# Gated retention: the exponents of a bank in one matmul, with the running sums of i placed by DMA as rows of the moving operand

## The chip, the cores and the metric

The kernel runs on one core of a Trainium2 chip. The metric is device time in microseconds (us) of one execution, as the median of three runs.

## What is computed

The reference is a decoder of two layers with normalization after each of its six blocks: linear attention, cross attention and an expert FFN, then gated retention, single-head cross attention and a routed expert FFN. The change touches the fourth block only. Its input is x of shape (32, 256, 256): 32 batch rows of 256 tokens. Of the block (16 heads of 16) this matters:

```python
q = rmsnorm(x @ Wq); k = rmsnorm(x @ Wk); v = rmsnorm(x @ Wv)
g = x @ Wg
gt = jax.nn.log_sigmoid(x @ Wgt) / GATE_NORM            # 16.0, one number a head and token
...
bc = jnp.cumsum(g, axis=-1)                             # of gt, within a chunk
decay = jnp.exp(bc[..., :, None] - bc[..., None, :])    # exp(bc_i - bc_j)
A = jnp.einsum('bhnid,bhnjd->bhnij', q, k) * jnp.where(mask, decay, 0.0)
o_intra = jnp.einsum('bhnij,bhnjd->bhnid', A, v)
...
o = rmsnorm(o); o = jax.nn.silu(g) * o
return o @ Wo
```

So for each head and each pair of tokens i, j of a chunk the kernel needs exp(bc_i - bc_j), with bc the running sum of the log decays.

## The kernel before

All six blocks run one after another in one program; each engine has a program of its own, written by hand, and engines wait for each other on semaphores. The order of the work is the order in which the code of an engine is written; there is no scheduler. The gated retention (`gated_retention`, tensors named D_...) takes some 880 us in the middle of the program. It makes one pass per batch row b (B = 32), here called a step: `steps` emits the first step, a hardware loop over b = 1 to 29, and the last two. The kernel uses chunks of 128 tokens, so a batch row has two chunks c (NT = 2).

The engines work on different batch rows at a time. In step b the pair products of row b are made, while the projections, norms and gates of row b + 1 (`nb`) and the output of row b - 1 pass through the same program. The pair work of a row is cut into four units n (RET_U = 4): unit n covers chunk n // 2 and eight of the 16 heads, two PSUM banks of four heads each. For a unit:

- TensorE, `exponents(b, n)`, writes bc_i - bc_j of the eight heads to ps_e. F (bf16) holds the running sums of a chunk, one partition a head, in three bf16 parts on the partition groups 0, 64 and 96, whose sum is the float32 number. Per bank one matmul of 512 columns, with F as weights and nsel (-1 where the partition belongs to the head) as moving operand, gives -bc_j; four matmuls of 128 columns, with sel (1 where it belongs) as weights and F as moving operand, add bc_i head by head.
- ScalarE, `exponential`, writes exp of ps_e to D_dexp; TensorE, `products`, writes q.k to ps_s; VectorE, `attend(b, n)` (att(n) in the text), multiplies the two into D_att; GpSimd, `causal`, sets the upper triangle to 0; TensorE, `values`, multiplies with v.

For row b + 1, F comes from `running_sums` on TensorE (c_bcT in PSUM) and from `split_sums` on VectorE: four operations that cut the sums into their three bf16 parts. The last one raises f_ready, for which TensorE waits at the head of the next step. F may be overwritten only after exponents(b, 3) has read it (e_done).

On GpSimd, `qkv_scale` makes D_rms from the sums of squares of row b + 1; VectorE's `scale_qk` needs it. `decayed` makes D_qd and D_kd of row b + 1 after causal(3). On TensorE `transpose_qd` (L1166) needs D_qd, and `cross` (L1211) needs the state that VectorE's `copy_state` writes after att(3). SP's queue in this stage issues only the loads of the next stage's weights, at its start.

The weights of this stage are loaded in ten transfers (RET_LOADS), on whose semaphore w_loaded TensorE, ScalarE and VectorE wait.

Of the kernel before, what the change touches and what calls it, by code (L numbers as in the profile page):

```python
# [7 lines left out]
F32 = mybir.dt.float32  # L8
BF16 = mybir.dt.bfloat16
I32 = mybir.dt.int32  # L10

P = 128
# [879 lines left out]
def retention_head(p):  # L892

    r, rg, half, e = p // 8, p // 4 % 2, p // 2 % 2, p % 2
    return half * 8 + (2 * r + rg) * 2 + e
# [8 lines left out]
    return order  # L904


RET_LOADS = 10


def retention_weights(nc, ctx):  # L910
    shapes = {"wqk": [P, KD, 2 * D], "wvg": [P, KD, 2 * D], "wgt": [P, KD, RET_H], "wo": [P, KD, D], "upto": [P, P],
              "after": [P, P], "head_mask": [P, 2], "block_mask": [P, P], "sel": [P, RET_H, P], "nsel": [P, RET_H, P]}
    w = {k: ctx.enter_context(nc.sbuf_tensor("D_" + k, shape, BF16 if k in ("sel", "nsel") else F32)) for k, shape in shapes.items()}
    return w, ctx.enter_context(nc.semaphore("D_w_loaded"))


def load_retention_weights(sp, w, w_loaded, i):
    for name in ("wqk", "wvg", "wgt", "wo"):
        sp.dma_start(w[name][:], i["L1_attn_" + name].rearrange("(k p) n -> p k n", p=P)).then_inc(w_loaded, 16)
    for name in ("upto", "after", "head_mask", "block_mask", "sel", "nsel"):  # L920
        sp.dma_start(w[name][:], i[name]).then_inc(w_loaded, 16)


def gated_retention(nc, res, ident, half, eps, w, w_loaded, prefetch):
# [12 lines left out]
    with ExitStack() as ctx:  # L937
# [3 lines left out]
        def psum(name, shape):  # L941
            return ctx.enter_context(nc.psum_tensor("D_" + name, shape, F32))

        wqk, wvg, wgt, wo, upto, after, head_mask, block_mask, sel, nsel = (w[k] for k in (
            "wqk", "wvg", "wgt", "wo",
            "upto",
            "after",
            "head_mask",
            "block_mask",
            "sel",  # L950
            "nsel"))
        st = sb("st", [P, NT, 6])
        mv = sb("mv", [P, NT, 2])
        veps = sb("veps", [P, NT])
# [51 lines left out]
        def sem(name):  # L1006
            return ctx.enter_context(nc.semaphore("D_" + name))
# [13 lines left out]
        y_step, y_ready, sg_ready, res_ready = map(sem, "y_step y_ready sg_ready res_ready".split())  # L1021
        msq_ready, rms_ready, kqd_ready, att_ready, oms_ready, orms_ready = map(
            sem, "msq_ready rms_ready kqd_ready att_ready oms_ready orms_ready".split())

        block = ctx.enter_context(nc.Block())

        def steps(engine, body):
# [3 lines left out]
            body(B - 2, prev=True, nxt=True, nxt2=False)  # L1031
            body(B - 1, prev=True, nxt=False, nxt2=False)

        @block.sync
        def _(sp):
            prefetch(sp)
        LOADED = 16 * RET_LOADS

        @block.gpsimd
        def _(pool):  # L1040
# [72 lines left out]
            nc.gpsimd.memset(half32[:], -0.5)  # L1113
            nc.gpsimd.memset(v[:], 0.0)
            nc.gpsimd.memset(ld[:], 0.0).then_inc(set_ready, 1)
            for b in range(2):
                norm_scale(b, False)
                keep_residual(b)
# [6 lines left out]
        def _(pe):  # L1125
# [19 lines left out]

            def running_sums(b):
                pe.wait_ge(ld_ready, b + 1)
                nc.tensor.matmul(c_bc[:, 0:H], upto[:], ld[:, 1, 0, 0:H], start=True, stop=True)
                nc.tensor.matmul(c_bc[:, H:2 * H], after[:], ld[:, 0, 0, 0:H], start=True, stop=True).then_inc(bc_done, 1)
                for c in range(NT):  # L1150
                    last = nc.tensor.matmul(c_bcT[:, c * P:(c + 1) * P], ld[:, c].rearrange("p s h -> p (s h)"), upto[:],
                                            start=True, stop=True)
                last.then_inc(bcT_done, 1)
# [15 lines left out]
            def exponents(b, n):  # L1169
                c, r = n // 2, n % 2  # L1170
                for bank in range(2):
                    pl = r * HT + bank * 4
                    nc.tensor.matmul(ps_e[:, bank], F[:, c], nsel[:, pl:pl + 4], start=True, stop=False)
                    for i in range(4):
                        last = nc.tensor.matmul(ps_e[:, bank, i * P:(i + 1) * P], sel[:, pl + i], F[:, c], start=False, stop=i == 3)  # L1175
                last.then_inc(e_done, 1)

            def products(b, n):
# [59 lines left out]
            def body(b, prev, nxt, nxt2):  # L1238
                nb = b + 1
                pe.wait_ge(f_ready, b + 1)  # L1240
                exponents(b, 0)
                pe.wait_ge(qkT_ready, b * 2 + 2)
                products(b, 0)
                if nxt:
                    transpose_x(nb)
                if prev:
                    pe.wait_ge(qdT_ready, b + 1)
                    transpose_o(b - 1)
                pe.wait_ge(exp_ready, b * U + 1)
                exponents(b, 1)  # L1250
                if nxt:
                    pe.wait_ge(xT_ready, nb + 1)
                    project(nb, 0, wqk, 0, qk_done)
                    pe.wait_ge(dec_ready, b + 1)
                    gates(nb)
                pe.wait_ge(att_raw, b * U + 1)
                products(b, 1)
                pe.wait_ge(qdT_ready, b + 1)
                if prev:
                    pe.wait_ge(o_ready, b)  # L1260
                if nxt:
                    project(nb, 1, wqk, 1, qk_done)
                pe.wait_ge(v_ready, b + 1)
                if prev:
                    pe.wait_ge(oT_ready, b)
                values(b, 0)
                pe.wait_ge(exp_ready, b * U + 2)
                exponents(b, 2)
                if nxt:
                    pe.wait_ge(qk_raw, b * 2 + 3)  # L1270
                    project(nb, 0, wvg, 0, vg_done)
                pe.wait_ge(att_raw, b * U + 2)
                products(b, 2)
                if nxt:
                    pe.wait_ge(qk_raw, b * 2 + 4)
                    project(nb, 1, wvg, 1, vg_done)
                    running_sums(nb)
                values(b, 1)
                if prev:
                    if nxt:  # L1280
                        pe.wait_ge(vg_raw, b * 2 + 3)
                    transpose_y(b - 1)
                pe.wait_ge(exp_ready, b * U + 3)
                exponents(b, 3)
                if prev:
                    project_out(b - 1)
                pe.wait_ge(att_raw, b * U + 3)
                products(b, 3)
                values(b, 2)
                pe.wait_ge(kqd_ready, b + 1)  # L1290
                if prev:
                    pe.wait_ge(res_ready, b)
                elif nxt:
                    pe.wait_ge(vg_raw, b * 2 + 3)
                state_update(b)
                if nxt:
                    pe.wait_ge(vg_raw, b * 2 + 4)
                    transpose_qk(nb, 0, 1)
                cross(b)
                values(b, 3)  # L1300
                if nxt:
                    transpose_qk(nb, 1, 0)
                    pe.wait_ge(qkT_ready, b * 2 + 3)
                    transpose_qd(nb)

            pe.wait_ge(w_loaded, LOADED)
            pe.wait_ge(set_ready, 1)
            transpose_x(0)
            pe.wait_ge(xT_ready, 1)
            project(0, 0, wqk, 0, qk_done)  # L1310
# [142 lines left out]
        def _(dve):  # L1453
# [87 lines left out]
            def add_out(b):  # L1541
                dve.wait_ge(resid_ready, b + 1)
                dve.wait_ge(w_done, b + 1)
                nc.vector.tensor_tensor(res[:, b], res[:, b], ps_f[0][:].rearrange("p (t d) -> p t d", t=NT), ALU.add)\
                    .then_inc(res_ready, 1)

            def body(b, prev, nxt, nxt2):
                nb = b + 1
                attend(b, 0)
                if prev:  # L1550
                    out_sums(b - 1)
                if nxt2:
                    norm_stats(b + 2)
                attend(b, 1)
                if nxt:
                    gate_parts(nb)
                if prev:
                    gated_out(b - 1)
                    dve.wait_ge(y_ready, b)
                silu_twice(b)  # L1560
                if nxt:
                    log_decay(nb)
                dve.wait_ge(av_done, b * U + 1)
                attend(b, 2)
                if nxt2:
                    norm_apply(b + 2)
                if nxt:
                    scale_qk(nb)
                dve.wait_ge(av_done, b * U + 2)
                if prev:  # L1570
                    add_out(b - 1)
                attend(b, 3)
                copy_state(b)
                if nxt:
                    dve.wait_ge(e_done, b * U + 4)
                    split_sums(nb)
                    dve.wait_ge(av_done, b * U + 4)
                    scale_v(nb)

            for b in range(2):  # L1580
                norm_stats(b)
                norm_apply(b)
            dve.wait_ge(set_ready, 1)
            gate_parts(0)
            log_decay(0)
            scale_qk(0)
# [990 lines left out]
```

## Time and profile before

| | |
|---|---|
| median of 3 runs | 2355.95 us (2353.84 to 2357.98) |
| the profiled execution, its own time | 2356.22 us |
| its span, first to last instruction | 2354.5 us |
| granted TensorE clock, mean over the span | 0.967 |
| busy: TensorE, VectorE, ScalarE, GpSimd | 93%, 61%, 47%, 39% |

The profile is of one execution. "Granted clock" is the share of full speed that TensorE's clock had: 1.00 is 2.4 GHz, 0.50 is 1.2 GHz. A matmul's duration in the rows includes its way through the array, so consecutive matmuls overlap; how fast they follow each other is seen from their starts. In brackets behind a row stands the time that its engine was idle before it, and what ended that idle time. PEld is TensorE's weight load, DVE is VectorE, ACT ScalarE, POOL GpSimd.

### The profile page before, as it was taken

Reading aid. Unit: us, or ns where it says so; the run is one execution under the profiler, and the core shown is the slowest. Engines: PE = TensorE matmul, PEld = TensorE weight load, DVE = VectorE, ACT = ScalarE, POOL = GpSimd, SP = SyncE. Lnnn points to the kernel's source line nnn. Section 1 sums busy time; section 2 is a strip of 40 time slices with the busy share of each in tenths; the row PEclk is TensorE's granted clock in tenths of the full one; section 3 lists DMA queues with packets and bytes.
Section 4 is the critical chain, followed back from the end, with each engine's and each line's share of the span. In section 5 each row is a group of like instructions: output and inputs, shape, how many; then the busy total and the mean of one; then the engine's idle time right before and its main releaser. Section 6 shows DMA issues by size and latency. Waiting matters only on the chain. (4 is left out here: it accounts for less than half of the span.)

```text
span 2354.5 us, 61724 instructions
## 1 busy us (share of the span) xinstructions
PE 2183.7 (93%) x24232; PEld 1572.2 (67%) x24232; DVE 1432.3 (61%) x3269; ACT 1111.8 (47%) x2349; POOL 925.9 (39%) x1315
## 2 busy tenths in 40 slices
PE   8899999999999979799999999999998699669996
PEld 6678888888888855556666666666665577446664
DVE  3388888888888847455555555555555478742221
ACT  2334343434343322376666666666665378512221
POOL 2211111111111100156666666666665377623332
PEclk9999999999999989899999999999999799869998
DMA  7400000000000012200000000000000022413330
GB/s 239 131 2 0 0 0 0 0 0 0 0 0 0 1 28 76 63 1 0 0 0 0 0 0 0 0 0 0 0 0 1 1 87 91 143 51 105 105 107 21
DMA packets 48286, 73.79 MB, mean 31 GB/s; under 512 B 5985, under 2 KB 36790, under 8 KB 48232
## 3 DMA queue, kind: packets, MB, share of 16 engines
q1 hardware_dynamic: 45160, 64.99, 8.5%
q0 software_dynamic: 3072, 8.07, 1.1%
q8 instruction: 34, 0.56, 0.1%
q14 instruction: 20, 0.16, 0.0%
HBM read 52.40 MB, written 20.97 MB: 31 GB/s over the span
## 5 line engine op out<-in xcount | busy, mean ns | idle before, releaser
L1514 DVE TENSOR_TENSOR D_att<-D_ps_s,D_dexp 128x1024 f32<-128x1024 f32 x128 | 156.8, 1225 | 191.9 <-PE D_ps_s L1183 153.5
L1084 POOL TENSOR_SCALAR_AFFINE_SELECT D_att<-D_att 128x1024 f32<-128x1024 f32 x128 | 140.2, 1095 | 263.9 <-DVE D_att L1514 263.9
L425 PE MATMUL B_ps_m<-B_wo,B_oT 128*128 128x256 f32 x1024 | 234.5, 382 | 1.2 <-ACT B_oT L543 1.2
L383 PE MATMUL B_ps_m<-B_xT,B_wq 128*128 128x256 f32 x1024 | 229.2, 382 | 0.8 <-ACT B_xT L530 0.8
L383 PEld LDWEIGHTS B_ps_m<-B_xT,B_wq 128*128 128x128 f32 x1024 | 192.2, 190 | 39.5 <-ACT B_kT_group L519 13.1
L425 PEld LDWEIGHTS B_ps_m<-B_wo,B_oT 128*128 128x128 f32 x1024 | 189.6, 190 | 28.4 <-ACT B_oT L543 1.7
L1092 POOL TENSOR_TENSOR D_orms<-D_oms,D_half 128x32 f32<-128x32 f32 x32 | 174.0, 5437 | 2.7
L600 DVE TENSOR_REDUCE B_mx<-B_ps_s 128x8 f32<-128x616 f32 x128 | 101.7, 794 | 105.6 <-PE B_ps_s L403 105.5
L525 ACT ACTIVATE B_qT<-B_ps_m 128x512 f32<-128x512 f32 x128 | 76.4, 597 | 166.2 <-PE B_ps_m L383 166.2
L1183 PE MATMUL D_ps_s<-D_q2T,D_kT 32*128 32x256 f32 x1024 | 146.7, 402 | 0.0
L1332 ACT ACTIVATE D_dexp<-D_ps_e 128x1024 f32<-128x1024 f32 x128 | 131.7, 1029 | 14.9 <-PE D_ps_e L1175 14.6
L617 DVE STREAM_TRANSPOSE B_pT<-B_prob 128x384 f32<-128x384 f32 x256 | 132.8, 557 | 4.4
L513 ACT ACTIVATE B_prob<-B_prob 128x616 f32<-128x616 f32 x128 | 89.2, 725 | 94.5 <-DVE B_prob L602 94.5
L1136 PE MATMUL D_ps_f<-D_wqk,D_xT 128*128 128x512 f32 x256 | 128.0, 624 | 0.8 <-ACT D_xT L1336 0.8
L1136 PE MATMUL D_ps_f<-D_wvg,D_xT 128*128 128x512 f32 x256 | 125.1, 612 | 0.0
L1370 ACT ACTIVATE D_q2T<-D_ps_f,D_head_mask 128x256 f32<-128x256 f32 x128 | 53.8, 472 | 143.5 <-PE D_ps_f L1159 143.5
L1183 PEld LDWEIGHTS D_ps_s<-D_q2T,D_kT 32*128 32x128 f32 x1024 | 90.4, 185 | 43.1 <-issue 34.0
L403 PEld LDWEIGHTS B_ps_s<-B_kT,B_qT 64*32 64x32 f32 x8192 | 93.3, 105 | 32.3 <-issue 30.2
L2337 PE MATMUL H_ps_h<-H_tokT,wi 128*128 128x512 f32 x256 | 113.3, 601 | 1.6 <-ACT H_tokT L2377 1.6
L2349 PE MATMUL H_ps_d<-wo,H_hT 128*128 128x256 f32 x512 | 113.0, 379 | 0.0
L403 PE MATMUL B_ps_s<-B_kT,B_qT 64*32 64x77 f32 x8192 | 107.6, 233 | 4.6 <-issue 2.6
L2349 PEld LDWEIGHTS H_ps_d<-wo,H_hT 128*128 128x128 f32 x512 | 96.7, 190 | 16.3 <-issue 3.8
(316 smaller groups left out, 4765.5 us busy)
## 6 DMA issues: line engine op xcount, KB each, us to landing
A_xT<-in_xT SPq DMA_DIRECT2D x16, 512.0 KB, 4.5
res<-in_x SPq DMA_DIRECT2D x16, 512.0 KB, 4.1
x_d<-res SPq DMA_DIRECT2D x8, 1024.0 KB, 4.5
wi<-in_L_ffn_wi SPq DMA_DIRECT2D x8, 1024.0 KB, 5.0
wo<-in_L_ffn_wo SPq DMA_DIRECT2D x8, 1024.0 KB, 7.5
out<-E_fin SPq DMA_DIRECT2D x7, 1024.0 KB, 7.1
C_wgu<-in_L_ffn_gate_up SPq DMA_DIRECT2D x8, 512.0 KB, 3.6
C_wdn<-in_L_ffn_down_proj SPq DMA_DIRECT2D x8, 256.0 KB, 2.8
```

The source lines that it names most:

```text
L383: last = nc.tensor.matmul(ps_m[:, bank, i * T:(i + 1) * T], wq[:, k, m * P:(m + 1) * P], xT[:, k], start=k == 0, stop=k == KD - 1)
L403: last = nc.tensor.matmul(ps_s[u % 2][q * G:(q + 1) * G, c, col:col + S], qT[rows, r * Q + q, (2 * u + g) * G:(2 * u + g + 1) * G], kT[row ...
L425: last = nc.tensor.matmul(ps_m[:, bank, 0:D], oT[:, q, r, t * P:(t + 1) * P], wo[:, r * Q + q], start=q + r == 0, stop=q + r == Q)
L617: last = nc.vector.transpose(pT[:, :, c, 2 * u:2 * u + 2].rearrange("p a g r j -> p (g r) a j"), prob[:, u, c].rearrange("p h (a j) -> p h ...
L1084: nc.gpsimd.affine_select(out=att[:, n % 2], in_=att[:, n % 2], compare_op=ALU.is_ge, fill=0.0, base=0, pattern=[[0, HT], [1, P]], channel ...
L1092: nc.gpsimd.tensor_tensor(orms[:], oms[:], half32[:], ALU.pow).then_inc(orms_ready, 1)
L1136: last = nc.tensor.matmul(ps_f[bank][:], xT[:, k, t * P:(t + 1) * P], w[:, k], start=k == 0, stop=k == KD - 1)
L1183: last = nc.tensor.matmul(ps_s[:, bank, hf * T:(hf + 1) * T], kT[rows, c, hf], q2T[rows, c, hf].rearrange("p e i -> p (e i)"), start=True, ...
L1332: nc.scalar.activation(dexp[:, n % 2], ps_e[:].rearrange("p a n -> p (a n)"), ACT.Exp).then_inc(exp_ready, 1)
L1514: nc.vector.tensor_tensor(att[:, n % 2].rearrange("p h i -> p (h i)"), ps_s[:].rearrange("p a n -> p (a n)"), dexp[:, n % 2], ALU.mult).th ...
L2337: last = nc.tensor.matmul(ps_h[m % 2][:], wi[:, u, k, m * P:(m + 1) * P], tokT[:, k], start=k == 0, stop=k == KD - 1)
L2349: last = nc.tensor.matmul(ps_d[t // 2][:, t % 2], hT[:, m, t * P:(t + 1) * P], wo[:, u, m], start=m == 0, stop=m == MI - 1)
```

## The change

One bank's exponents become one matmul of 512 columns, with F as weights and a new moving operand `picks` of shape [128, 16, 2, 128] (partition, head, chunk, i; bf16). It holds -1 on the partitions of a head, as nsel did, and on partitions 32, 33 and 34 the three parts of bc_i of that head. F holds 1 on the same three partitions: a memset writes 16.0 to one partition of `ld`, whose running sum with `upto` (1/16) is 1. Three DMAs from SP's queue, within SBUF, place the rows: each takes 16 partitions of F, 512 bytes each (8 KB), to one partition of picks. They are issued in every step after f_ready, and TensorE waits for them (`rows_in`) ahead of the step's first exponents. To let the heads stand in F in the order of their positions, the columns of Wgt are reordered, and the two small running sums undo this with a strided view. picks replaces sel and nsel: one load of 1 MB for two of 512 KB.

In VectorE's program the wait for e_done and `split_sums(nb)` move from behind att(3) and copy_state to ahead of att(3).

```diff
-RET_LOADS = 10
+RET_LOADS = 9
...
         @block.sync
         def _(sp):
+            def place_rows(b):
+
+                sp.wait_ge(f_ready, b + 1)
+                for i, s in enumerate((0, 2, 3)):
+                    sp.dma_start(picks[32 + i:33 + i].rearrange("o h c i -> o h (c i)"),
+                                 F[32 * s:32 * s + H].rearrange("h c i -> h (c i)")).then_inc(rows_in, 16)
+
             prefetch(sp)
-        LOADED = 16 * RET_LOADS
+            sp.wait_ge(w_loaded, LOADED)
+            place_rows(0)
+            with sp.Fori(1, B) as b:
+                place_rows(b)
...
             nc.gpsimd.memset(ld[:], 0.0).then_inc(set_ready, 1)
+            pool.wait_ge(set_ready, 1)
+            nc.gpsimd.memset(ld[0:1, :, 1, 0:3], 16.0).then_inc(set_ready, 1)
...
-                nc.tensor.matmul(c_bc[:, 0:H], upto[:], ld[:, 1, 0, 0:H], start=True, stop=True)
-                nc.tensor.matmul(c_bc[:, H:2 * H], after[:], ld[:, 0, 0, 0:H], start=True, stop=True).then_inc(bc_done, 1)
+                by_head = [ld[:, c, 0, 0:H].rearrange("p (m f e) -> p f m e", f=2, e=2) for c in range(NT)]
+                nc.tensor.matmul(c_bc[:, 0:H], upto[:], by_head[1], start=True, stop=True)
+                nc.tensor.matmul(c_bc[:, H:2 * H], after[:], by_head[0], start=True, stop=True).then_inc(bc_done, 1)
...
                 for bank in range(2):
                     pl = r * HT + bank * 4
-                    nc.tensor.matmul(ps_e[:, bank], F[:, c], nsel[:, pl:pl + 4], start=True, stop=False)
-                    for i in range(4):
-                        last = nc.tensor.matmul(ps_e[:, bank, i * P:(i + 1) * P], sel[:, pl + i], F[:, c], start=False, stop=i == 3)
+                    last = nc.tensor.matmul(ps_e[:, bank], F[:, c], picks[:, pl:pl + 4, c], start=True, stop=True)
                 last.then_inc(e_done, 1)
...
                 pe.wait_ge(f_ready, b + 1)
+                pe.wait_ge(rows_in, b * 48 + 48)
                 exponents(b, 0)
...
                 if prev:
                     add_out(b - 1)
+                if nxt:
+                    dve.wait_ge(e_done, b * U + 4)
+                    split_sums(nb)
                 attend(b, 3)
                 copy_state(b)
                 if nxt:
-                    dve.wait_ge(e_done, b * U + 4)
-                    split_sums(nb)
                     dve.wait_ge(av_done, b * U + 4)
                     scale_v(nb)
```

VectorE's program at the end of a step of the loop, from scale_qk on, before the change (D_att is att(3), D_F and D_Fr are split_sums, D_state is copy_state):

```order
L1476 TENSOR_SCALAR D_qk<-D_qk,D_rms 128x256 x4
L1544 TENSOR_TENSOR res<-res,D_ps_f 128x512
L1514 TENSOR_TENSOR D_att<-D_ps_s,D_dexp 128x1024
L1519 TENSOR_TENSOR D_state<-D_ps_f,D_block_mask 128x256
L1503 CAST D_F<-D_ps_c 128x256
L1505 TENSOR_TENSOR D_Fr<-D_ps_c,D_F 64x256
L1507 CAST D_F<-D_Fr 64x256
L1509 TENSOR_TENSOR D_F<-D_Fr,D_F 32x256
L1481 TENSOR_SCALAR D_v<-D_v_raw,D_rms 128x8x2x16 x2
```

and the same place of the changed kernel:

```order
L1490 TENSOR_SCALAR D_qk<-D_qk,D_rms 128x256 x4
L1558 TENSOR_TENSOR res<-res,D_ps_f 128x512
L1517 CAST D_F<-D_ps_c 128x256
L1519 TENSOR_TENSOR D_Fr<-D_ps_c,D_F 64x256
L1521 CAST D_F<-D_Fr 64x256
L1523 TENSOR_TENSOR D_F<-D_Fr,D_F 32x256
L1528 TENSOR_TENSOR D_att<-D_ps_s,D_dexp 128x1024
L1533 TENSOR_TENSOR D_state<-D_ps_f,D_block_mask 128x256
L1495 TENSOR_SCALAR D_v<-D_v_raw,D_rms 128x8x2x16 x2
```

The four operations of split_sums have moved ahead of D_att and D_state; the operation on res before them is add_out.

SP's program in the changed kernel, from the last load of the next stage's weights on: the loop over b is new, with three transfers in each pass (the rows between the branches), and the three ahead of it are those of the first step.

```order
+L2513 DMA betaT<-in_L_ffn_ln_beta 128x2x1
+L1042 DMA D_picks<-D_F 1x16x256 x3
+L1048 UNCONDITIONAL_BRANCH
+L1048 ISA
+L1042 DMA D_picks<-D_F 1x16x256 x3
+L1048 REGISTER_ALU
+L1048 COMPARE_AND_BRANCH
```

In the old program nothing stands behind that load on SP in this stage; now SP waits for f_ready 32 times and issues 96 transfers.

## Rows read from the trace of the kernel before

**Rows 1.** One step of the retention loop, busy time of each engine and granted clock.
```profile
core 0: us, PE busy (x) PEld busy (x) DVE busy (x) ACT busy (x) POOL busy (x), PEclk, DMA share, GB/s
1411.79:1438.15 26.36, 25.64 (x211) 16.37 (x211) 14.61 (x31) 17.61 (x42) 16.84 (x18) 1.00 0.00 0
```
**Rows 2.** Timeline of TensorE into the next step; start, length, engine, line, operation.
```profile
1434.53 0.60 PE L1159 MATMUL D_ps_f<-ident,D_qk 128*128 128x128 f32 x4
1435.21 0.66 PE L1211 MATMUL D_ps_oT<-D_qdT,D_state 128*64 128x128 f32 x8
1436.14 0.65 PE L1195 MATMUL D_ps_oT<-D_att,D_v 128*32 128x128 f32 x16 [0.27 <-POOL D_att L1084]
...
1437.67 0.41 PE L1166 MATMUL D_ps_f<-ident,D_qd 128*128 128x128 f32 x2 [0.29 <-POOL D_kd L1076]
1438.14 0.39 PE L1173 MATMUL D_ps_e<-D_nsel,D_F 128*128 128x512 bf16 x1
```
**Rows 3.** Timeline of VectorE, the second part of the step.
```profile
1426.02 1.23 DVE L1514 TENSOR_TENSOR D_att<-D_ps_s,D_dexp 128x1024 f32<-128x1024 f32 x1 [1.01 <-ACT D_dexp L1332]
...
1431.45 1.14 DVE L1476 TENSOR_SCALAR D_qk<-D_qk,D_rms 128x256 f32<-128x256 f32 x4 [3.56 <-POOL D_rms L1070]
1432.65 0.69 DVE L1544 TENSOR_TENSOR res<-res,D_ps_f 128x512 f32 x1
1433.60 1.23 DVE L1514 TENSOR_TENSOR D_att<-D_ps_s,D_dexp 128x1024 f32<-128x1024 f32 x1 [0.26 <-PE D_ps_s L1183]
...
1435.08 0.41 DVE L1503 CAST D_F<-D_ps_c 128x256 bf16<-128x256 f32 x1
...
1437.07 0.86 DVE L1481 TENSOR_SCALAR D_v<-D_v_raw,D_rms 128x256 f32<-128x256 f32 x2
```
**Rows 4.** Timeline of ScalarE in the same step.
```profile
1411.78 0.38 ACT L1371 ACTIVATE D_kT<-D_ps_f 128x256 f32<-128x256 f32 x1
...
1421.39 0.60 ACT L1340 ACTIVATE D_qk<-D_ps_f 128x512 f32<-128x512 f32 x1 [2.24 <-PE D_ps_f L1136]
...
1424.96 1.02 ACT L1332 ACTIVATE D_dexp<-D_ps_e 128x1024 f32<-128x1024 f32 x1
```
**Rows 5.** Timeline of TensorE: exponents(b, 1) and what follows.
```profile
1414.76 0.38 PE L1173 MATMUL D_ps_e<-D_nsel,D_F 128*128 128x512 bf16 x1
1414.98 0.39 PE L1175 MATMUL D_ps_e<-D_F,D_sel 128*128 128x128 bf16 x4
...
1415.64 1.94 PE L1136 MATMUL D_ps_f<-D_wqk,D_xT 128*128 128x512 f32 x4
```
**Rows 6.** Single lines, all executions: shortest/median/longest in ns.
```profile
L1509 DVE TENSOR_TENSOR D_F<-D_Fr,D_F x32: 423/729/730, 986.7 to 1805.1; 32x256 bf16<-32x256 f32 x32
L1076 POOL TENSOR_TENSOR D_qd<-D_qk,D_dec x32: 622/700/702, 985.4 to 1804.9; 128x256 f32<-128x256 f32 x32
L1076 POOL TENSOR_TENSOR D_kd<-D_qk,D_dec x32: 621/801/802, 985.9 to 1805.5; 128x256 f32<-128x256 f32 x32
```
**Rows 7.** Timeline of SP's queue: two issues of small transfers, one after another.
```profile
968.57 0.43 SPq L2496 DMA_DIRECT2D gateT<-in_L_ffn_gateT  x1
969.04 0.47 SPq L2497 DMA_DIRECT2D gammaT<-in_L_ffn_ln_gamma  x1
```
**Rows 8.** DMA issues: KB each, median us from issue to landing.
```profile
before<-in_before SPq DMA_DIRECT2D x1, 64.0 KB, 2.6
...
gateT<-in_L_ffn_gateT SPq DMA_DIRECT2D x1, 8.0 KB, 2.4
```
**Rows 9.** Busy time and granted clock of three stretches with a gap of TensorE (columns as in rows 1).
```profile
116.00:119.00 3.00, 1.08 (x81) 0.79 (x66) 2.93 (x5) 0.72 (x1) 0.00 (x0) 1.00 0.02 5
119.50:122.50 3.00, 3.00 (x49) 2.21 (x35) 2.93 (x5) 0.75 (x2) 2.04 (x3) 0.50 0.04 11
133.00:138.00 5.00, 3.06 (x129) 2.68 (x129) 4.90 (x8) 0.84 (x2) 0.88 (x2) 1.00 0.01 3
```
**Rows 10.** Timeline of TensorE in the first step, at clock 0.50: exponents(0, 1) and what follows.
```profile
992.29 0.63 PE L1173 MATMUL D_ps_e<-D_nsel,D_F 128*128 128x512 bf16 x1
...
993.99 3.19 PE L1136 MATMUL D_ps_f<-D_wqk,D_xT 128*128 128x512 f32 x4
```

More of the change, by code:

```diff
@@ L904, in retention_positions @@
     return order
-RET_LOADS = 10
+RET_LOADS = 9
 def retention_weights(nc, ctx):
     shapes = {"wqk": [P, KD, 2 * D], "wvg": [P, KD, 2 * D], "wgt": [P, KD, RET_H], "wo": [P, KD, D], "upto": [P, P],
-              "after": [P, P], "head_mask": [P, 2], "block_mask": [P, P], "sel": [P, RET_H, P], "nsel": [P, RET_H, P]}
-    w = {k: ctx.enter_context(nc.sbuf_tensor("D_" + k, shape, BF16 if k in ("sel", "nsel") else F32)) for k, shape in shapes.items()}
+              "after": [P, P], "head_mask": [P, 2], "block_mask": [P, P], "picks": [P, RET_H, NT, P]}
+    w = {k: ctx.enter_context(nc.sbuf_tensor("D_" + k, shape, BF16 if k == "picks" else F32)) for k, shape in shapes.items()}
     return w, ctx.enter_context(nc.semaphore("D_w_loaded"))
@@ L919, in load_retention_weights @@
         sp.dma_start(w[name][:], i["L1_attn_" + name].rearrange("(k p) n -> p k n", p=P)).then_inc(w_loaded, 16)
-    for name in ("upto", "after", "head_mask", "block_mask", "sel", "nsel"):
+    for name in ("upto", "after", "head_mask", "block_mask", "picks"):
         sp.dma_start(w[name][:], i[name]).then_inc(w_loaded, 16)
@@ L942, in psum @@
             return ctx.enter_context(nc.psum_tensor("D_" + name, shape, F32))
-        wqk, wvg, wgt, wo, upto, after, head_mask, block_mask, sel, nsel = (w[k] for k in (
+        wqk, wvg, wgt, wo, upto, after, head_mask, block_mask, picks = (w[k] for k in (
             "wqk", "wvg", "wgt", "wo",
@@ L949, in gated_retention @@
             "block_mask",
-            "sel",
-            "nsel"))
+            "picks"))
         st = sb("st", [P, NT, 6])
@@ L1023, in gated_retention @@
             sem, "msq_ready rms_ready kqd_ready att_ready oms_ready orms_ready".split())
+        rows_in = sem("rows_in")
         block = ctx.enter_context(nc.Block())
@@ L1032, in steps @@
             body(B - 1, prev=True, nxt=False, nxt2=False)
+        LOADED = 16 * RET_LOADS
         @block.sync
         def _(sp):
+            def place_rows(b):
[3 more added lines that the diff above has]
+                                 F[32 * s:32 * s + H].rearrange("h c i -> h (c i)")).then_inc(rows_in, 16)
             prefetch(sp)
-        LOADED = 16 * RET_LOADS
+            sp.wait_ge(w_loaded, LOADED)
+            place_rows(0)
+            with sp.Fori(1, B) as b:
+                place_rows(b)
         @block.gpsimd
@@ L1306, in _ @@
             pe.wait_ge(w_loaded, LOADED)
-            pe.wait_ge(set_ready, 1)
+            pe.wait_ge(set_ready, 2)
             transpose_x(0)
@@ L1582, in _ @@
                 norm_apply(b)
-            dve.wait_ge(set_ready, 1)
+            dve.wait_ge(set_ready, 2)
             gate_parts(0)
@@ L2559 @@
     arrays["L1_attn_wvg"] = np.concatenate([given["L1_attn_Wv"], given["L1_attn_Wg"][:, placed]], 1)
-    arrays["L1_attn_wgt"], arrays["L1_attn_wo"] = given["L1_attn_Wgt"], given["L1_attn_Wo"][placed]
+    heads = [retention_head(p) for p in range(RET_H)]
+    arrays["L1_attn_wgt"], arrays["L1_attn_wo"] = given["L1_attn_Wgt"][:, heads], given["L1_attn_Wo"][placed]
     row, col = np.arange(P)[:, None], np.arange(P)[None, :]
@@ L2566 @@
     arrays["block_mask"] = ((row // RET_D == col // RET_D) / 4).astype(np.float32)
-    heads = np.array([retention_head(p) for p in range(RET_H)])
-    of_head = (row % 32 == heads) & (row // 32 != 1)
-    arrays["sel"] = np.repeat(of_head[:, :, None], P, 2).astype(ml_dtypes.bfloat16)
-    arrays["nsel"] = -arrays["sel"]
+    of_head = (row % 32 == np.arange(RET_H)) & (row // 32 != 1)
+    arrays["picks"] = np.repeat(-of_head[:, :, None].astype(ml_dtypes.bfloat16), NT * P, 2).reshape(P, RET_H, NT, P)
     arrays = {k: np.ascontiguousarray(a) for k, a in arrays.items()}
```

## The prediction

> **What bounds the kernel now.** I read first which stage the change touches. The gated retention runs 32 steps, one per batch row b. Nearly all of them repeat to a hundredth of a microsecond, so one step can stand for all: from its first exponent matmul at 1411.79 us [rows 1] to that of the next at 1438.14 [rows 2], 26.36 us. In it TensorE is busy 25.64 us at a granted clock of 1.00 [rows 1], so at first sight TensorE sets the step. The second view is the timeline of the other engines, to see how much room they have. VectorE's last attend of a step, att(3), starts at 1433.60 after an idle time of only 0.26 us [rows 3]. So a chain through ScalarE, VectorE and GpSimd ends just 0.26 us before TensorE would need it. The reader should follow that chain backwards: att(3) stands in VectorE's program behind add_out (1432.65), this behind scale_qk (1431.45), which waited 3.56 us for GpSimd's D_rms; GpSimd stands behind causal(2), which needs att(2) at 1426.02, which waited 1.01 us for ScalarE [rows 3]. ScalarE's exponential(2) at 1424.96 stands behind the softplus and its table loads, and these behind the copy of the second projection of q and k at 1421.39, which waited 2.24 us for TensorE [rows 4]. After att(3), causal(3) and then D_qd and D_kd are made on GpSimd; TensorE waits for both (0.27 us for D_att, 0.29 us for D_kd) and then begins the next step's exponents [rows 2]. So the loop is closed by TensorE in its first third, and by the other three engines from 1421 on.
>
> **The change part by part.** *Exponents.* A step has four groups, each of two banks. A group of two 512-column and eight 128-column matmuls runs from 1414.76 to 1415.64, 0.88 us; in it a 512-column matmul has 0.22 us to the next one's start [rows 5]. The new group is two such matmuls, 0.44 us, so a group saves 0.44 us and a step 1.76 us of TensorE. Of the four groups only the first two stand ahead of the projection that feeds ScalarE at 1421.39, so the chain above moves up by at most 0.88 us. I take 0.80: the first products also need ScalarE's last copy of kT, which ends at 1412.16, 0.37 us after the exponents begin [rows 4], and a group of 0.44 us leaves hardly any room behind it.
>
> *split_sums moves ahead of att(3).* In the step its four operations and the gaps between them take 1435.08 to 1437.07, 1.99 us [rows 3]. The last of the four took 0.73 us in the loop and 0.42 in the one execution ahead of the loop [rows 6]. In its new place GpSimd has nothing to run (it has finished D_rms and waits for att(3)), so I take the 0.42 and get 1.99 - 0.31 = 1.68 us; the upper bound is 1.99. The Trainium skill (SBUF — State Buffer, Who interferes with whom) says that VectorE and GpSimd share one pair of ports as an exclusive lock and that a VectorE operation with two inputs in SBUF can be blocked by a GpSimd operation that reads SBUF. The trace agrees, with 0.73 beside D_qd and 0.42 without it; by the lock the step would be costed as I do here, without it 0.31 us dearer.
>
> Queued behind the moved split on VectorE are att(3), copy_state and scale_v; on att(3) wait causal(3) and, behind it in GpSimd's program, D_qd and D_kd; on these waits TensorE. The 0.26 us of idle time ahead of att(3) is the only cover. So att(3) moves by 1.68 - 0.26 - 0.80 = +0.62 us. Behind it something comes back: D_qd and D_kd took 0.70 and 0.80 us in the loop and at least 0.62 each [rows 6], because they met split_sums, which is now gone from there; scale_v can still meet D_kd. I take 0.16 of the possible 0.26 us. The step then changes by +0.62 - 0.16 = +0.46 us. Over the 31 boundaries between steps that is +14 us. The bounds: all 0.88 gained, split 1.68, both GpSimd operations at 0.62: 1.68 - 0.26 - 0.88 - 0.26 = +0.28, or +9 us. Only 0.70 gained, split 1.99, nothing back on GpSimd: +1.03, or +32 us.
>
> *The three transfers.* They are new work on SP's queue, which is otherwise empty in the loop. Consecutive issues there stand 0.47 us apart [rows 7], so the third starts 0.94 us after the first; 8 KB took 2.4 us from issue to landing and 64 KB 2.6 [rows 8]. No transfer inside SBUF is in the trace; I take 2.5. With 0.1 for SP's wait the rows are in 3.5 us after split_sums. What hides them: from the end of split_sums, that is the start of att(3), to the next exponents the old step has 1433.60 to 1438.14, 4.54 us, and the new one about 4.4. So they cost nothing in the loop, with 0.9 us to spare; without the cover each microsecond beyond would cost 31. Before the first step nothing hides them: +3.5 us, once. Fewer weight transfers (nine for ten, the same bytes), the reordered columns of the running sums and the extra memset I cost at nothing: they lie before the stage or keep their sizes.
>
> *TensorE's clock.* This is new. TensorE now finishes its part of a step early and waits for att(3): the matmul for the state (L1211), which starts 0.08 us after the transposes of q and k before it (1434.53 + 0.60) [rows 2], waits for copy_state behind att(3). TensorE arrives there some 1.2 to 1.7 us earlier and copy_state ends 0.62 later, so a gap of about 2 us opens in every step, followed by short matmuls with waits between them. In the trace, after 3.0 us in which TensorE was busy 1.08 us, the granted clock stood at 0.50 (1.2 GHz) in the following stretch; after another gap, with 3.06 us busy of 5.0, it stayed at 1.00 (2.4 GHz) [rows 9]. So a gap of this size has gone both ways. At 0.50 a group of exponents takes 992.29 to 993.99, 1.70 us instead of 0.88 [rows 10]: half speed. A fall would meet the head of the next step, where the chain still runs through TensorE. One new group then costs 0.4 us more, and a stretch as long as the 3.0 us shown at most 1.5; I take 1.1 for a fall, between the group alone and the whole stretch, as part of it is spent waiting. With falls at half of the boundaries, 16 x 1.1 = +18 us; none and all of them are the bounds, 0 and +34.
>
> *Sum.* The profiled execution took 2356.2 us (span 2354.5, and 1.7 around it), 0.3 above the median of the runs, so the same number serves for both. 2356.2 + 14 + 3.5 + 18 = 2392 us.
>
> **The rivals.** *The clock holds.* The same without the last term: 2356.2 + 14 + 3.5 = 2374 us, with the bounds above 2368 to 2392. For it: the second gap of [rows 9], and TensorE stays busy some 23.9 of 26.8 us. Against: here the gap returns 31 times.
>
> *TensorE keeps setting the step (faster).* If the later att(3) reached nobody, the whole 1.76 us would come off: 31 x 1.76 = -55, +3.5: 2305 us. It speaks for it that TensorE is busy 97% of the step [rows 1]. Against it: TensorE already waits for D_att and D_kd at the boundary [rows 2], both behind att(3). It decides when the moved split occupies VectorE for less than 0.80 + 0.26 + 0.16 = 1.22 us; below that each tenth gains 3 us, but its four operations alone, without gaps, sum to more.
>
> *The rows land late.* If a transfer within SBUF takes over 3.4 us from issue to landing, PE's wait for rows_in sets the step. At 4.5 us it adds 1.1 x 31 = 34 us to the 2374: 2408 us. Against it: the smallest transfers of [rows 8].
>
> *It cancels.* With 0.60 us less on the moved split than I take, or as much more gained ahead of it, the step stays as it is: 2356 to 2360.
>
> **How the numbers follow.** A measurement of this kernel can tell about 0.2%, 4.7 us, from no change. Chances: falls of the clock 0.50; the clock holds 0.32; late rows 0.06; TensorE sets the step, wholly or in part, 0.07; it cancels 0.05. The first three are slower: 0.88. The range reaches from 2364, a little below the lower bound of the held clock, to 2412, which takes in most of the falls at every boundary; the forecast's own range is 2380 to 2412. I predict 2392 us.
>
> **What would show it.** In the changed kernel's profile: groups of two exponent matmuls 0.44 us long; split_sums 1.6 to 1.7 us, with its last operation near 0.42; att(3) ending its idle time on VectorE's own split, not on TensorE; an idle time of TensorE of about 2 us, ended by D_state, in each step; a step of 26.8 us while the clock is at 1.00 and about a microsecond more after a fall; the last transfer landing ahead of TensorE's arrival, so that no exponents wait for a DMA except the first. The prediction is wrong if att(3) still waits for TensorE, if exponents wait for a DMA in the loop, or if the step is below 26.36 us.

## The result and the profile after

The changed kernel takes 2401.75 us as the median of four runs (2399.56 to 2403.88), against 2355.3 us for the kernel before: a ratio of 1.0196, 95% interval 1.0178 to 1.0213. The profiled execution took 2400.05 us with a span of 2398.3, 43.8 us more than the span of before; the granted clock over the span is 0.955.

The first view is again busy time and granted clock by stretch. A period runs from the first exponents of one step to those of the next, and where one step passes into the next is a boundary. Shown are one step that the clock left alone, one that it did not, and all 31 periods together, from the first step to the start of the last:

```profile
core 0: us, PE busy (x) PEld busy (x) DVE busy (x) ACT busy (x) POOL busy (x), PEclk, DMA share, GB/s
1378.72:1405.88 27.16, 24.19 (x178) 14.41 (x179) 14.75 (x31) 17.33 (x41) 16.57 (x18) 1.00 0.00 1
1433.68:1463.69 30.01, 27.97 (x179) 17.24 (x178) 13.96 (x31) 17.56 (x41) 16.58 (x18) 0.84 0.00 1
992.80:1851.50 858.70, 769.59 (x5502) 462.72 (x5503) 450.04 (x951) 535.31 (x1233) 503.46 (x548) 0.96 0.00 1
```

and the same 31 periods of the kernel before:

```profile
987.52:1806.72 819.20, 796.16 (x6496) 507.47 (x6495) 450.48 (x953) 543.78 (x1237) 511.61 (x548) 0.99 0.00 0
```

An undisturbed step has gone from 26.36 us [rows 1] to 27.16, though TensorE is busy 1.45 us less in it. The 31 periods together are 39.5 us longer; 30 of them at +0.80 make 24.0, the first period 0.5, and the other 15 us lie in the steps where the clock fell. The first exponents start 5.3 us later (992.80 for 987.52), and what comes behind the last step's start gives about 1 us back. That is the 43.8.

Now the undisturbed step itself, VectorE's second part; it answers to [rows 3]:

```profile
1392.15 1.22 DVE L1528 TENSOR_TENSOR D_att<-D_ps_s,D_dexp 128x1024 f32<-128x1024 f32 x1 [0.20 <-ACT D_dexp L1346]
1393.29 1.31 DVE L1483 TENSOR_SCALAR D_xn<-res,D_mv,D_rstd 128x256 f32 x2
1398.16 1.14 DVE L1490 TENSOR_SCALAR D_qk<-D_qk,D_rms 128x256 f32<-128x256 f32 x4 [3.56 <-POOL D_rms L1082]
1399.22 0.68 DVE L1558 TENSOR_TENSOR res<-res,D_ps_f 128x512 f32 x1
1399.82 0.42 DVE L1517 CAST D_F<-D_ps_c 128x256 bf16<-128x256 f32 x1
...
1401.06 0.42 DVE L1523 TENSOR_TENSOR D_F<-D_Fr,D_F 32x256 bf16<-32x256 f32 x1
1401.51 1.22 DVE L1528 TENSOR_TENSOR D_att<-D_ps_s,D_dexp 128x1024 f32<-128x1024 f32 x1
```

Count from the start of each step (1378.72, and 1411.79 before). att(2) stands at 13.43 us, 0.80 ahead of its old 14.23. scale_qk stands at 19.44, only 0.22 ahead of 19.66. The split runs from 1399.82 to 1401.51, 1.69 us, directly behind add_out, and att(3) starts at 22.79, where it was at 21.81: 0.98 later. Between att(2) and scale_qk, 0.58 us of the gain was lost. The place is norm_apply, the TENSOR_SCALAR on D_xn (L1469 before, L1483 now), which lasts 1.31 us for its two. The kernel before, VectorE:

```profile
1427.16 0.73 DVE L1469 TENSOR_SCALAR D_xn<-res,D_mv,D_rstd 128x256 f32 x2
```

and GpSimd at the same place, first before the change, then after it:

```profile
1426.10 1.10 POOL L1084 TENSOR_SCALAR_AFFINE_SELECT D_att<-D_att 128x1024 f32<-128x1024 f32 x1
1428.07 0.61 POOL L1063 COPY res<-D_xn 128x512 f32 x1 [0.87 <-DVE D_xn L1469]
```

```profile
1383.85 5.44 POOL L1104 TENSOR_TENSOR D_orms<-D_oms,D_half 128x32 f32<-128x32 f32 x1
...
1393.04 1.10 POOL L1096 TENSOR_SCALAR_AFFINE_SELECT D_att<-D_att 128x1024 f32<-128x1024 f32 x1
1394.78 0.61 POOL L1075 COPY res<-D_xn 128x512 f32 x1 [0.64 <-DVE D_xn L1483]
```

causal(1) starts 14.32 us into the step as it did before (14.31): it stands in GpSimd's program behind the power of the output norm, 5.44 us long, and the small operations after it. norm_apply used to start at 15.37, 0.04 before causal(1) ended. It now starts at 14.57, 0.25 behind the start of causal(1), and takes 0.58 us longer. All of that is in the first of its two operations. The line alone (shortest/median/longest in ns) shows the two sizes: 0.41 us for the median, which is that of an operation that meets nothing, and 1.00 for the longest.

```profile
L1483 DVE TENSOR_SCALAR D_xn<-res,D_mv,D_rstd x64: 397/406/997, 967.1 to 1810.5; 128x256 f32 x58, 128x256 f32<-128x256 f32 x6
```

The changed kernel also holds a step without the meeting. In the step that the clock did not leave alone (1433.68 to 1463.69) att(2) came 2.9 us later; causal(1) ran from 1449.71 to 1450.81, norm_apply started behind it, and its two operations took 0.73 us again:

```profile
1451.16 0.73 DVE L1483 TENSOR_SCALAR D_xn<-res,D_mv,D_rstd 128x256 f32 x2
```

keep_residual, the copy to res, and behind it causal(2) and D_rms wait for norm_apply, so scale_qk gets what is left. The Trainium skill (SBUF — State Buffer, Who interferes with whom) counts tensor_scalar among the VectorE operations that can contend with GpSimd for the port pair the two share: the one that issues first has it for its whole instruction, and the other is blocked meanwhile. The trace agrees: the first operation starts 0.25 us into a select that is already running and ends just behind it, 1.00 us long instead of 0.41.

TensorE at the boundary; it answers to [rows 2]:

```profile
1400.57 0.60 PE L1174 MATMUL D_ps_f<-ident,D_qk 128*128 128x128 f32 x4
1403.12 0.66 PE L1224 MATMUL D_ps_oT<-D_qdT,D_state 128*64 128x128 f32 x8 [1.95 <-DVE D_state L1533]
1404.05 0.64 PE L1208 MATMUL D_ps_oT<-D_att,D_v 128*32 128x128 f32 x16 [0.27 <-POOL D_att L1096]
...
1405.31 0.41 PE L1181 MATMUL D_ps_f<-ident,D_qd 128*128 128x128 f32 x2
1405.88 0.60 PE L1188 MATMUL D_ps_e<-D_picks,D_F 128*128 128x512 bf16 x2 [0.16 <-issue]
```

TensorE waits 1.95 us for D_state, a gap that was not there, and no longer for D_kd. From att(3) to the exponents it is 4.37 us, 0.17 less than before: D_qd and D_kd take 0.62 each now that no split meets them. What the clock does after such a gap is seen one step later, in the stretch ahead of a fall and the fall (busy time and granted clock), and in TensorE's rows there:

```profile
1426.69:1429.84 3.15, 1.34 (x18) 0.91 (x8) 3.02 (x7) 1.11 (x3) 0.00 (x0) 1.00 0.00 0
1429.84:1440.08 10.24, 9.79 (x51) 6.47 (x52) 2.99 (x7) 4.78 (x10) 3.35 (x4) 0.50 0.01 2
```

```profile
1430.29 1.12 PE L1224 MATMUL D_ps_oT<-D_qdT,D_state 128*64 128x128 f32 x8 [1.95 <-DVE D_state L1533]
```

The same eight matmuls take 1.12 us instead of 0.66. The clock fell to 0.50 at ten of the 31 boundaries, for 3.4 us mostly, once for 6.8 and three times for 10.24. Before the change it fell at none of them. A fall of 3.4 us that stands alone makes its step 27.63 us and the next one 27.72 (starts at 1214.67, 1242.30 and 1270.02), 1.0 us more for the two; the long fall shown makes its step 27.80 and the next 30.01, at whose end the clock falls again.

The transfers, all executions of their line: issue time shortest/median/longest, who waited (us, times), and the time to landing:

```profile
L1042 SPq DMA_DIRECT2D D_picks<-D_F x96: 502/589/984, 989.1 to 1848.7; - x96
...
  PE D_ps_e L1188: 3.2, 1
...
DMA to landing us min/median/max: 1.8/1.8/2.5
```

TensorE waited for the rows once, before the first step.

### The profile page after: what moved, and what is told of

The parts are those of the page before. It is cut to its first block and busy times, and to the rows that moved or that the text cites. A ratio compares the mean times of both kernels' runs of the same rounds, so it can differ in the third digit from the quotient of the medians.

```text
span 2398.3 us, 59899 instructions
## 1 busy us (share of the span) xinstructions
PE 2158.2 (90%) x23208; PEld 1526.0 (64%) x23208; DVE 1431.8 (60%) x3269; ACT 1104.6 (46%) x2349; POOL 918.3 (38%) x1316
## 5 line engine op out<-in xcount | busy, mean ns | idle before, releaser
L383 PEld LDWEIGHTS B_ps_m<-B_xT,B_wq 128*128 128x128 f32 x1024 | 192.2, 190 | 39.5 <-ACT B_kT_group L519 13.1
L403 PEld LDWEIGHTS B_ps_s<-B_kT,B_qT 64*32 64x32 f32 x8192 | 93.5, 106 | 32.3 <-issue 30.2
```

The costliest lines, as they stand in the source:

```text
L383: last = nc.tensor.matmul(ps_m[:, bank, i * T:(i + 1) * T], wq[:, k, m * P:(m + 1) * P], xT[:, k], start=k == 0, stop=k == KD - 1)
L403: last = nc.tensor.matmul(ps_s[u % 2][q * G:(q + 1) * G, c, col:col + S], qT[rows, r * Q + q, (2 * u + g) * G:(2 * u + g + 1) * G], kT[row ...
```

## The experiments

Theory: the step is set by the chain through VectorE's att(3); the moved split lengthens it by 1.7 us, and of the 0.8 us that shorter exponents give, most is lost where norm_apply meets causal(1). The gap that opens on TensorE lets its clock fall, which costs some 15 us on top. Rivals: the transfers or the rows make the loss; the clock makes it, or falls for a reason other than the gap; the power on GpSimd sets the chain by its length, not by where causal(1) lands.

**e1_move_alone**, the kernel before with only the move, no transfers and the old matmuls:

```diff
+                if nxt:
+                    dve.wait_ge(e_done, b * U + 4)
+                    split_sums(nb)
                 attend(b, 3)
                 copy_state(b)
                 if nxt:
-                    dve.wait_ge(e_done, b * U + 4)
-                    split_sums(nb)
```

> The kernel before with one edit: split_sums stands ahead of att(3); the exponents are made as before, and no rows are placed. Theory A (the moved split on VectorE's chain is the cost): nothing is gained ahead of it, att(3) comes 1.70 - 0.26 = 1.44 us later, D_qd and D_kd give back 0.17, so a step takes 26.36 + 1.27 = 27.6 us, and the kernel 2355 + 31 x 1.27 = 2395 us while the clock holds, up to 15 more if it falls. Theory B (the three transfers and the wait for them are the cost): the step stays at 26.36 and the kernel at 2355 us.

Measured: 2394.07 us (2392.16 to 2395.71), ratio 1.0163 (1.0146 to 1.0180). One step (columns as above):

```profile
1403.16:1430.60 27.44, 25.21 (x208) 16.37 (x211) 14.26 (x31) 17.54 (x41) 16.56 (x18) 1.00 0.00 0
```

The move alone lengthens the step by 1.08 us; without any transfer it makes 38.7 of the 46.4 us. The clock fell at three boundaries only, so the clock is not the cause of this part.

**e2_old_place**, the changed kernel with the split back behind att(3) and copy_state (the reverse of the edit above).

> The changed kernel with split_sums back behind att(3) and copy_state; exponents and transfers as changed. Theory A: att(3) comes at about 21.2 us of the step instead of 22.8, TensorE no longer waits 1.95 us for D_state and the clock holds; but split_sums ends at about 24.5 and the rows land 2.9 us later, at 27.4, so the wait for the rows takes the place of the other one: a step of 27.4 us, 2395 us. Theory A2 (the rows are hidden here too, as they were in the changed kernel): a step of 26.0 us, 2350 us. Theory C (the falls of the clock are the main loss, whatever waits): above 2395 us, with falls in most steps.

Measured: 2458.52 us (2457.41 to 2460.16), ratio 1.0434 (1.0417 to 1.0452). TensorE at a boundary, and the sum over all such waits (us in total, times, longest):

```profile
1432.96 0.41 PE L1181 MATMUL D_ps_f<-ident,D_qd 128*128 128x128 f32 x2 [0.29 <-POOL D_kd L1088]
1435.44 0.61 PE L1188 MATMUL D_ps_e<-D_picks,D_F 128*128 128x512 bf16 x2 [2.07 <-DMA D_picks<-D_F]
```

```profile
PE D_ps_e L1188 <- DMA D_picks<-D_F: 67.0, 32, 2.8
```

```profile
1405.38:1435.44 30.06, 27.09 (x179) 16.25 (x179) 14.42 (x31) 17.67 (x40) 16.84 (x18) 0.89 0.00 1
```

The wait for the rows came in every step, as expected; the time missed the expected one by 63 us. The reason is the clock: it falls 30 times in the 31 periods, for 3.4 or 6.8 us, no step of the loop is free of it, and the steps are 28.5 to 30.2 us long. So the move has a use. It hides the transfers, and left in its old place the split costs far more.

**e3_split_in_idle**, the changed kernel with the split moved further ahead, into VectorE's wait of 3.56 us for D_rms:

```diff
                 if nxt:
+                    dve.wait_ge(e_done, b * U + 4)
+                    split_sums(nb)
                     scale_qk(nb)
                 dve.wait_ge(av_done, b * U + 2)
                 if prev:
                     add_out(b - 1)
-                if nxt:
-                    dve.wait_ge(e_done, b * U + 4)
-                    split_sums(nb)
                 attend(b, 3)
```

> The changed kernel with split_sums moved further ahead, in front of scale_qk, where VectorE waits 3.56 us for GpSimd. exponents(b, 3) end at 17.1 us of the step, scale_qk starts at 19.4, so the 1.7 us fit into the idle time. Theory A: att(3) comes at 21.2 us instead of 22.8, the step is 25.6 us and the gap of TensorE shrinks to some 0.3 us, so the clock holds: 2355 - 31 x 0.76 + 5 for the first step = 2337 us. Rival (VectorE is not what binds; TensorE's new waits or the transfers are): the step stays at 27.2 us, 2400 us.

Measured: 2338.45 us (2334.52 to 2339.68), ratio 0.9928 (0.9911 to 0.9945). VectorE, TensorE at the boundary, and a step:

```profile
1444.46 0.42 DVE L1517 CAST D_F<-D_ps_c 128x256 bf16<-128x256 f32 x1 [1.29 <-PE D_ps_e L1188]
...
1446.73 1.14 DVE L1490 TENSOR_SCALAR D_qk<-D_qk,D_rms 128x256 f32<-128x256 f32 x4 [0.55 <-POOL D_rms L1082]
...
1448.51 1.22 DVE L1528 TENSOR_TENSOR D_att<-D_ps_s,D_dexp 128x1024 f32<-128x1024 f32 x1
```

```profile
1450.11 0.66 PE L1224 MATMUL D_ps_oT<-D_qdT,D_state 128*64 128x128 f32 x8 [0.26 <-DVE D_state L1533]
```

```profile
1427.29:1452.88 25.59, 24.18 (x178) 14.42 (x179) 14.88 (x31) 17.33 (x41) 16.57 (x18) 1.00 0.00 1
```

scale_qk still waits for D_rms, so the split costs nothing here. att(3) is back to 21.22 us into the step, the gap on TensorE shrinks from 1.95 to 0.26 us, and the clock holds in the whole loop. Split off the chain: 1.57 us a step; no falls: the rest of the 63 us.

**e4_no_power** replaces the power of the output norm (which is left out so) by a product of the same shape, so that causal(1) comes ahead of norm_apply again:

```diff
-                nc.gpsimd.tensor_tensor(orms[:], oms[:], half32[:], ALU.pow)
+                nc.gpsimd.tensor_tensor(orms[:], oms[:], half32[:], ALU.mult)
```

> The changed kernel with GpSimd's power of 32 x 2 numbers (D_orms, 5.44 us) replaced by a product, so the output norm of this block is left out. GpSimd then makes causal(1) some 4 us earlier, and VectorE's norm_apply no longer runs beside it. Theory A (norm_apply took 1.31 instead of 0.73 us because it met causal(1) on GpSimd): norm_apply takes 0.73 us, and an undisturbed step 27.17 - 0.58 = 26.6 us. Rival (norm_apply is longer for another reason, or the step is bound elsewhere): 27.2 us.

Measured: 2375.8 us, one run. VectorE, and the only step of the loop that no fall touches:

```profile
1580.33 0.73 DVE L1483 TENSOR_SCALAR D_xn<-res,D_mv,D_rstd 128x256 f32 x2
```

```profile
1565.75:1592.34 26.59, 24.08 (x178) 14.41 (x179) 14.96 (x31) 17.33 (x41) 10.46 (x18) 1.00 0.00 1
```

norm_apply is back at 0.73 us and the step 0.57 shorter, as much as the stretch had cost: it is the meeting with causal(1) that took the gain. The clock fell at 24 of the 31 boundaries here, although the gap ahead of D_state is a little shorter (1.78 us).

**e5_fill_gap**, the changed kernel with two more matmuls on TensorE, whose result nobody reads, ahead of the wait for D_state:

```diff
                     transpose_qk(nb, 0, 1)
+                pe.wait_ge(exp_ready, b * U + 4)
+                for bank in range(2):
+                    nc.tensor.matmul(ps_e[:, bank], upto[:], wqk[:, 0], start=True, stop=True)
                 cross(b)
```

> The changed kernel with two float32 matmuls of 512 columns added on TensorE ahead of the matmul that waits for D_state; they write to ps_e, which is free there, and nobody reads them. Two such matmuls took 1.8 us in the projections, the gap is 1.95 us. Theory A (the gap makes the clock fall, and the falls cost some 14 us of the 46): the clock stays at 1.00 in all steps of the loop, every step takes 27.2 us, and the kernel 2386 us. Rival (the falls have another cause, as the waits for GpSimd or the start of a step): falls as in the changed kernel, 2400 us, or more, as TensorE has more to do.

Measured: 2382.45 us (2381.62 to 2387.28), ratio 1.0119 (1.0102 to 1.0136). TensorE and a step:

```profile
1397.76 1.88 PE L1315 MATMUL D_ps_e<-D_wqk,D_upto 128*128 128x512 f32 x4
1399.88 0.66 PE L1224 MATMUL D_ps_oT<-D_qdT,D_state 128*64 128x128 f32 x8 [0.23 <-DVE D_state L1536]
```

```profile
1402.64:1429.82 27.18, 25.92 (x182) 15.07 (x183) 14.75 (x31) 17.34 (x41) 16.58 (x18) 1.00 0.00 1
```

More work, and 19 us less. The step stays at 27.18, as the chain does not run through these matmuls, but the clock falls at none of the boundaries. e3, where the gap shrinks to 0.26 us without any added work, has no fall either. So the gap is the cause of the falls, and they cost 15 to 19 us: 16.0 by the 31 periods of the two profiles (858.7 and 842.7), 19 by the medians.

**e6_keep_later**, the changed kernel with GpSimd's keep_residual, which waits for norm_apply, put behind causal(2) and the making of D_rms:

```diff
                 causal(b, 1)
-                if nxt2:
-                    keep_residual(b + 2)
                 causal(b, 2)
                 if nxt:
                     qkv_scale(b + 1)
+                if nxt2:
+                    keep_residual(b + 2)
```

> The changed kernel with one edit on GpSimd: keep_residual(b + 2) behind qkv_scale instead of ahead of causal(2), so that D_rms no longer stands behind norm_apply. Theory A (the step is set by att(2), norm_apply beside causal(1), keep_residual, causal(2), D_rms, scale_qk, add_out, split, att(3)): D_rms comes about 1.2 us earlier, of which att(3) gets 1.0 before add_out meets TensorE's project_out; a step of 26.2 us and 2355 - 5 + 5 = 2355 us, up to 10 more with falls of the clock. Rival (norm_apply is not on the chain): 27.2 us, 2400 us.

Measured: 2370.62 us (2368.13 to 2376.16), ratio 1.0078 (1.0060 to 1.0096). VectorE and an undisturbed step:

```profile
1460.67 2.08 DVE L1483 TENSOR_SCALAR D_xn<-res,D_mv,D_rstd 128x256 f32 x2
1464.33 1.46 DVE L1490 TENSOR_SCALAR D_qk<-D_qk,D_rms 128x256 f32<-128x256 f32 x4 [1.58 <-POOL D_rms L1082]
```

```profile
1446.09:1472.39 26.30, 24.14 (x178) 14.42 (x179) 15.87 (x31) 17.32 (x41) 16.57 (x18) 1.00 0.00 1
```

The step came as expected (26.30 for 26.2): norm_apply may now last 2.08 us, beside two selects, and nobody on the chain waits for it. The time missed by more than it had allowed for falls. With a gap of 1.43 us the clock fell at eight of the boundaries; three of the falls lasted 6.8 us, and each made the step behind it 28.93 us long.

**e7_idle_and_keep**, the edits of e3 and e6 together.

> The changed kernel with both edits: split_sums ahead of scale_qk, and keep_residual behind qkv_scale. Theory A: what is left on VectorE's chain is no longer in the way, TensorE sets the step again: its work of 25.64 - 1.76 = 23.9 us and its waits at the boundary, about 1.1 us: 25.0 us a step, 2355 - 31 x 1.36 + 5 = 2318 us. Rival (the step with split_sums in the idle time is bound by something else than norm_apply's chain): 25.6 us, 2338 us, as without the second edit.

Measured: 2327.4 us (2324.03 to 2329.2), ratio 0.9883 (0.9867 to 0.9900). VectorE and a step:

```profile
1439.03 2.09 DVE L1483 TENSOR_SCALAR D_xn<-res,D_mv,D_rstd 128x256 f32 x2
1441.63 0.42 DVE L1517 CAST D_F<-D_ps_c 128x256 bf16<-128x256 f32 x1 [0.51 <-PE D_ps_e L1188]
...
1442.88 0.72 DVE L1523 TENSOR_TENSOR D_F<-D_Fr,D_F 32x256 bf16<-32x256 f32 x1
1443.63 1.14 DVE L1490 TENSOR_SCALAR D_qk<-D_qk,D_rms 128x256 f32<-128x256 f32 x4
```

```profile
1424.50:1449.78 25.28, 24.15 (x179) 14.42 (x179) 15.91 (x31) 17.29 (x41) 16.66 (x18) 1.00 0.00 1
```

The fastest complete version, 27.7 us below the kernel before; the expected 25.0 us a step was 0.3 too low (steps of 25.28 and 25.37 us take turns). The two edits don't add up: D_rms is early now and scale_qk waits for VectorE itself, that is for the split, which waits 0.51 us for exponents(b, 3) and meets keep_residual with its last operation (0.72 us again).

**e8_no_rows**, e2 without the three transfers and without the wait for them, so that bc_i is missing from the exponents:

```diff
-            sp.wait_ge(w_loaded, LOADED)
-            place_rows(0)
-            with sp.Fori(1, B) as b:
-                place_rows(b)
...
-                pe.wait_ge(rows_in, b * 48 + 48)
```

> The changed kernel with split_sums back in its old place and without the three transfers and the wait for them; the rows for i stay 0, so bc_i is left out of the exponents. Theory A (with split_sums behind att(3) the rows came 2.07 us late in every step, and with that gap the clock fell in every step; this is the whole loss of 2458 us): no gap at the head of the step, no falls, and of the 1.76 us saved on TensorE the part that the first two groups bring to the chain, less norm_apply beside causal(1): a step of 25.4 to 25.7 us, 2355 - 31 x 0.8 = 2330 us. Rival (the single matmul with the strided moving operand, or the order behind att(3), is slow by itself): above 2355 us.

Measured: 2328.87 us (2324.31 to 2332.21), ratio 0.9887 (0.9868 to 0.9906). A step:

```profile
1399.91:1425.37 25.46, 24.06 (x179) 14.42 (x179) 14.90 (x31) 17.33 (x42) 16.82 (x18) 1.00 0.00 0
```

With the split where it was and nothing to wait for, single matmuls are worth 0.90 us a step, 26 us in all. The difference to e2 is 130 us: 64 of them are the waits for the rows (31 of 2.07); the other 66 are left, by difference, for the clock, which fell behind those waits. No run holds the one without the other.

## Why the prediction was right in direction and too low in size

Of the 43.8 us by the profiles, 24.0 are the longer step, 0.5 the first period, 15 the falls and 5.3 the later start, less 1. The step is the term that was mis-sized, and in it the gain that was to reach att(3).

- **Exponents, 0.44 us a group.** Confirmed: a group starts at 1381.31 and the projection behind it at 1381.74, 0.43 us later, where [rows 5] had 0.88.

```profile
1381.31 0.59 PE L1188 MATMUL D_ps_e<-D_picks,D_F 128*128 128x512 bf16 x2
1381.74 1.97 PE L1150 MATMUL D_ps_f<-D_wqk,D_xT 128*128 128x512 f32 x4
```

- **"I take 0.80" of gain ahead of att(3): this term failed.** The 0.80 arrived at att(2), and the prediction carried it on to att(3) as if nothing in between could take it. 0.58 of it went into norm_apply, which had started 0.04 us before causal(1) ended and now starts inside it. Then 0.14 came back, as add_out follows scale_qk after 1.06 us instead of 1.20. What reached add_out is 0.36. e4 gave the 0.58 back without causal(1) in the way, and e6 took norm_apply off the chain with the power left as it is: 0.86 us a step.
- **Split 1.68 us, last operation 0.42.** Measured 1.69 and 0.42.
- **Cover 0.26 us.** Measured 0.35 (start of add_out to its successor, 0.95 before and 0.60 now): the row's idle time of 0.26 counted add_out at its full length, which its successor overlaps.
- **att(3) +0.62 us.** With the two terms above, 1.69 - 0.35 - 0.36 = +0.98. **Give-back 0.16:** 0.17. **Step +0.46:** +0.80, inside the bounds of +0.28 to +1.03, and 24 us instead of 14 for the loop. The bounds held although their lowest gain was 0.70 and 0.36 came: the upper one had also taken 1.99 for the split and nothing for the give-back. That is luck in part.
- **The rows hidden in the loop, 3.5 us once.** Confirmed. TensorE waits 3.2 us for them ahead of the first step, and from its first running sums to its first exponents it is 8.03 us (984.77 to 992.80) where it was 4.62 (982.90 to 987.52): 3.4 more. e8, without the transfers, has 4.62 there again. 1.8 us to landing, where 2.5 was taken, left more room in the loop than reckoned. The other 1.9 of the 5.3 us are there before a transfer is issued: 0.5 is the later start of TensorE's first work of this stage (968.03 for 967.54), and in the stretch from there to the running sums the granted clock was 0.70 on average instead of 0.83.
- **A gap of about 2 us, falls at half of the boundaries, +18 us.** The gap is 1.95 us. Falls came at ten boundaries instead of 16. One that stands alone cost 1.0 us, close to the 1.1 taken, but two of the three of 10.24 us cost 3.9 each, with the short one that follows them; together 15 us by the periods, 19 by e5. That the sum was about right, with fewer and dearer falls than assumed, is luck. By e5 and e3 the cause is shown; which of the gaps lead to a fall is open. e1 has 1.43 us in a step of the loop and three falls, e6 1.43 and eight, e4 1.78 and 24, the changed kernel 1.95 and ten.
- **The rivals.** That the clock holds is refuted by the ten falls. That TensorE sets the step is refuted by the gap in every step; e8 shows that even without the move only 0.90 of the 1.76 us would come off. The late rows are not in this kernel, but they are the price of the old place: e2 has them, with 2.07 us a step.

## What to carry to other kernels

Work put directly ahead of the last operation of a closing chain is paid nearly in full, and the same work put into an earlier wait on the same engine (3.56 us here, two operations further up) is free: the four operations cost 1.6 us a step or nothing. A gain upstream must be followed operation by operation to the place where it is wanted; one that arrives 0.8 us earlier may run into another engine's operation that has not moved. And time taken from TensorE that turns into one idle stretch may be charged a second time by its clock, so the gap should be closed on the side that makes TensorE wait.

## What the runs showed of the hardware

- Two TENSOR_SCALARs of 128x256 float32 on VectorE take 0.73 us alone, 1.31 beside one affine select of 1.10 us on GpSimd, and 2.09 beside two. The select's own time does not change (1.09 to 1.10 us).
- A transfer of 8 KB within SBUF landed 1.8 us after its issue, faster than the loads of the same size from outside [rows 8]; three in a row occupied SP for 1.77 us in all.
- A wait of TensorE of 1.43 us (e1, e6), 1.78 (e4) or 1.95 (the changed kernel) ahead of the eight matmuls with D_state was enough, in some steps, for the granted clock to fall from 1.00 to 0.50, for 3.4 to 10.24 us. In e2 it was a wait of 2.07 us ahead of the exponents. With 0.23 to 0.26 us ahead of D_state (e3, e5, e7, e8) it never fell in the loop.
